# Non-causal attention layers: the engine that issues the store and the read back of the outputs

## The diff under test

The store and the read back of each output chunk (`turn_output`) are issued in GpSimd's program, in a loop over heads and chunks, and no longer in SyncE's. Their semaphores, sizes and access patterns stay the same. GpSimd's second clearing of a mask buffer, with its waits, moves into that loop, ahead of the first chunk of the last head. SyncE's other transfers keep their order.

```diff
--- before.py
+++ after.py
@@ -624,8 +624,6 @@
                     v_loaded = (sem["v_loaded0"], sem["v_loaded1"])
                     a_loaded = (sem["a_loaded0"], sem["a_loaded1"])
                     b_loaded = (sem["b_loaded0"], sem["b_loaded1"])
-                    o_stored = (sem["o_stored0"], sem["o_stored1"])
-                    o_read = (sem["o_read0"], sem["o_read1"], sem["o_read2"], sem["o_read3"])
                     row = (sem["row0"], sem["row1"], sem["row2"], sem["row3"])
                     qk_stored = (sem["qk_stored0"], sem["qk_stored1"], sem["qk_stored2"], sem["qk_stored3"])
 
@@ -667,14 +665,6 @@
                         src = mask_dram[c * QC:(c + 1) * QC].rearrange("(g t) h e -> t h g e", t=GT)
                         for k in range(GT):
                             sp.dma_start(dst[k::GT, :, k * E:(k + 1) * E], src[k]).then_inc(signal, 16)
-
-                    def turn_output(n, c):
-                        sp.wait_ge(sem["o_split"], past["o_split"] + n * NCH + c + 1)
-                        sp.dma_start(o_dram[n, c * QC:(c + 1) * QC, :].rearrange("(t p) d -> p t d", p=P),
-                                     o_hl[:, c % 2]).then_inc(o_stored[c % 2], 16)
-                        sp.wait_ge(o_stored[c % 2], past[f"o_stored{c % 2}"] + 16 * (2 * n + c // 2 + 1))
-                        sp.dma_start(o_rows[n * GT:(n + 1) * GT, c * NG8 // 4:(c + 1) * NG8 // 4, :],
-                                     o_dram[n, c * QC:(c + 1) * QC, :].rearrange("(g t) d -> t g d", t=GT)).then_inc(o_read[c], 16)
 
                     moves(sp, store_qk, load_qk)
                     for s in range(2):
@@ -691,8 +681,6 @@
                         if 1 <= n < H - 1:
                             sp.wait_ge(sem["pv_done"], past["pv_done"] + PV_CREDIT + n * ST)
                             load_values(n + 1)
-                        if n > 0:
-                            turn_output(n - 1, NCH - 1)
                         if 1 <= n <= 3:
                             if n == 1:
                                 sp.wait_ge(sem["mask_zero"], past["mask_zero"] + 1)
@@ -710,11 +698,20 @@
                                 sp.wait_ge(sem["scores_ready"], past["scores_ready"] + (n + 1) * ST)
                                 load_k(n + 2)
                                 load_q(n + 2, NCH - 1, NCH)
-                            turn_output(n, c)
-                    turn_output(H - 1, NCH - 1)
 
                 @block.gpsimd
                 def _(pool):
+                    o_stored = (sem["o_stored0"], sem["o_stored1"])
+                    o_read = (sem["o_read0"], sem["o_read1"], sem["o_read2"], sem["o_read3"])
+
+                    def turn_output(n, c):
+                        pool.wait_ge(sem["o_split"], past["o_split"] + n * NCH + c + 1)
+                        pool.dma_start(o_dram[n, c * QC:(c + 1) * QC, :].rearrange("(t p) d -> p t d", p=P),
+                                     o_hl[:, c % 2]).then_inc(o_stored[c % 2], 16)
+                        pool.wait_ge(o_stored[c % 2], past[f"o_stored{c % 2}"] + 16 * (2 * n + c // 2 + 1))
+                        pool.dma_start(o_rows[n * GT:(n + 1) * GT, c * NG8 // 4:(c + 1) * NG8 // 4, :],
+                                     o_dram[n, c * QC:(c + 1) * QC, :].rearrange("(g t) d -> t g d", t=GT)).then_inc(o_read[c], 16)
+
                     pool.memset(shared[:, 0:4096], 0.0).then_inc(sem["bd_zero"], 1)
                     pool.wait_ge(sem["bd_zero"], past["bd_zero"] + 1)
                     for s in range(2):
@@ -726,9 +723,13 @@
                         pool.wait_ge(sem[f"mix_stored{s}"], past[f"mix_stored{s}"] + 64)
                     pool.wait_ge(sem["consts_set"], past["consts_set"] + 3)
                     pool.memset(shared[:, :], 0.0).then_inc(sem["mask_zero"], 1)
-                    pool.wait_ge(sem["mask_zero"], past["mask_zero"] + 1)
-                    pool.wait_ge(sem["mx_reduced"], past["mx_reduced"] + H * NG - 1)
-                    pool.memset(bd_mask3, 0.0).then_inc(sem["mask_zero"], 1)
+                    for n in range(H):
+                        for c in range(NCH):
+                            if n == H - 1 and c == 0:
+                                pool.wait_ge(sem["mask_zero"], past["mask_zero"] + 1)
+                                pool.wait_ge(sem["mx_reduced"], past["mx_reduced"] + H * NG - 1)
+                                pool.memset(bd_mask3, 0.0).then_inc(sem["mask_zero"], 1)
+                            turn_output(n, c)
 
 
                 @block.tensor
```

## The computation

```python
q = jnp.einsum('btc,hdc->bhtd', x, Wq)
k = jnp.einsum('btc,hdc->bhtd', x, Wk)
...
v = jnp.einsum('bthe,bted->bhtd', mix_v, proj_v)
scores = jnp.einsum('bhid,bhjd->bhij', q * scale, k)
probs = jax.nn.softmax(scores, axis=-1)
attn = jnp.einsum('bhij,bhjd->bihd', probs, v)
...
mask_o = jax.nn.one_hot(sel_o, E, dtype=x.dtype).sum(axis=3)
res = jnp.einsum('bthe,bthd,efd->bthf', mask_o, attn, Wo)
return res.sum(axis=2)
```

```python
x = x + 0.5 * _L0_ffn_ref(_layernorm(x, axis=-1), ...)
x = x + _L0_attn_ref(_layernorm(x, axis=-1), ...)
x = x + 0.5 * _L0_ffn_ref(_layernorm(x, axis=-1), ...)
x = x + 0.5 * _L1_ffn_ref(...)
x = x + _L1_attn_ref(...)
x = x + 0.5 * _L1_ffn_ref(...)
```

## Baseline

| what | us |
|---|---|
| time, median of 3 (4337.72 to 4346.48) | 4344.5 |
| the profiled execution's own time | 4341.89 |
| its span | 4340.2 |
| TensorE matmuls (PE) busy | 3827.9 (88%) |
| VectorE (DVE) busy | 3523.5 (81%) |
| ScalarE (ACT) busy | 3181.4 (73%) |
| GpSimd (POOL) busy | 69.3 (2%) |

### Profiler output for the unedited kernel

How to read it: one execution, slowest core, us unless ns; L and a number is a source line. 1 busy time by engine, 2 the same in 40 slices (tenths; PEclk the granted TensorE clock), 3 DMA queues, 4 the chain that set the end, 5 groups by cost and what they waited for, 6 DMA issues and landing times. The chain is left out here.

```text
span 4340.2 us, 84067 instructions
## 1 busy us (share of the span) xinstructions
PE 3827.9 (88%) x34059; PEld 2478.5 (57%) x34059; DVE 3523.5 (81%) x4934; ACT 3181.4 (73%) x5230; POOL 69.3 (2%) x47
## 2 busy tenths in 40 slices
PE   4479999999999979999999984699999999999777
PEld 2226666666666746656566662256666666666655
DVE  6759999999999748888888847589999999998565
ACT  3369898888989558877788842488889898988322
POOL 0000000000000000000000000000000000000011
PEclk8779999999999979999999987889999999999888
DMA  4852333323232100000000007813332323232200
GB/s 114 224 147 37 49 42 46 41 39 50 39 50 33 18 20 1 2 1 1 1 1 2 1 16 208 227 23 45 44 45 39 51 38 48 39 46 22 58 1 10
DMA packets 578753, 208.41 MB, mean 48 GB/s; under 512 B 495920, under 2 KB 553392, under 8 KB 578368
## 3 DMA queue, kind: packets, MB, share of 16 engines
q1 hardware_dynamic: 578368, 203.04, 25.9%
HBM read 114.72 MB, written 88.08 MB: 47 GB/s over the span
## 5 line engine op out<-in xcount | busy, mean ns | idle before, releaser
L973 DVE TENSOR_TENSOR prob<-prob 128x1024 f16<-128x1024 f32 x1024 | 1348.6, 1365 | 136.0 <-ACT prob L870 131.5
L864 ACT ACTIVATE fold<-psum 128x512 f16<-128x512 f32 x2048 | 1202.0, 610 | 184.5 <-PE psum L753 158.4
L784 PE MATMUL psum<-vpack,prob 128*128 128x129 f16 x8192 | 1137.3, 220 | 46.8 <-DVE prob L973 44.0
L786 PE MATMUL psum<-vpack,prob 128*128 128x129 f16 x8192 | 1133.2, 220 | 0.0
L870 ACT ACTIVATE prob<-psum 128x1024 f32<-128x1024 f32 x1024 | 1050.7, 1031 | 22.4 <-PE psum L767 22.1
L784 PEld LDWEIGHTS psum<-vpack,prob 128*128 128x128 bf16 x8192 | 797.2, 98 | 235.7 <-DVE prob L973 118.9
L786 PEld LDWEIGHTS psum<-vpack,prob 128*128 128x128 f16 x8192 | 802.2, 98 | 205.4 <-issue 1.5
L753 PE MATMUL psum<-qkv 128*128 128x512 f16 x2048 | 799.6, 394 | 68.1 <-ACT fold L864 65.3
L767 PE MATMUL psum<-qkv 65*128 65x512 f16 x2048 | 782.3, 382 | 0.0
L766 PE MATMUL psum<-qkv 128*128 128x512 f16 x2048 | 777.9, 380 | 2.7 <-ACT prob L870 2.5
L959 DVE TENSOR_TENSOR fold<-fold 128x2048 f16<-128x2048 f16 (+2 forms) x768 | 599.0, 780 | 68.9 <-ACT fold L864 51.4
(11 more groups left out here) (216 smaller groups left out, 4323.4 us busy)
## 6 DMA issues: line engine op xcount, KB each, us to landing
qkv<-qk_dram SPq DMA_DIRECT2D x108, 256.0 KB, 4.8
qkv<-qk_dram SPq DMA_DIRECT2D x336, 64.0 KB, 4.2
pv_dram<-arena SPq DMA_DIRECT2D x32, 512.0 KB, 4.4
qk_dram<-fold SPq DMA_DIRECT2D x32, 512.0 KB, 5.3
v_dram<-arena SPq DMA_DIRECT2D x16, 1024.0 KB, 6.8
vpack<-v_dram SPq DMA_DIRECT2D x32, 512.0 KB, 6.9
o_dram<-o_now SPq DMA_DIRECT2D x128, 128.0 KB, 2.2
arena<-o_dram SPq DMA_DIRECT2D x128, 128.0 KB
```

The source lines that it names most:

```text
L784: pe.matmul(o_ps[:, b, 0:2 * D + 1], p_hi(i)[:, cols], v, start=kt == 0 and b % 2 == 0, stop=False, skip_group_check=True)
L786: mm = pe.matmul(o_ps[:, b, 0:2 * D + 1], p_lo(i)[:, cols], v, start=False, stop=kt == NT - 1, skip_group_check=True)
L864: act.activation(fold[:, gr % 2, i % 2, kc * QC:(kc + 1) * QC], work[p % 2], ACT.Copy, scale=1.0 / MAX_UNIT).then_inc(sem["work_copied"], 1)
L973: dve.tensor_tensor(p_lo(i), prob[:, i % PB, :], p_hi(i), ALU.subtract).then_inc(sem["lo_done"], 1)
```

## Timing with the edit

About level: a run takes 0.33% more time than it did.

The changed kernel takes 4354.51 us (median of 7, 4349.49 to 4359.42), the kernel before, on the same chip, 4339.54 us (median of 7, 4337.13 to 4346.48). The ratio is 1.0033, with a 95% interval of 1.0023 to 1.0043: about 15 us slower.

A forecast was written before the change was run, and what follows sets the result against it. The prediction took TensorE to bound the steady heads, with VectorE close behind. Heads at 0 and the two layer ends at 2 to 6 us gave 4344.5 + 5 = about 4350 us, range 4336 to 4398 us.

The forecast's parts named there:

- Steady heads: In the steady heads no engine waits for a transfer, so freeing SyncE's queue of stores and read backs gains 0.
- GpSimd holding up VectorE: In the heads GpSimd's issues stall VectorE 0.66 us a chunk, 84 us, half perhaps hidden: about 4390 us; chance one in five.
- Ends of the layers: At each layer's end GpSimd's two issues at worst double the 3.2 us to TensorE's start: 1 to 3 us a layer.
- The way to the other side: In the heads a freed SyncE loads rows and keys sooner, removing 19 us of TensorE's waits over 32 heads: about 4325 us.

## Review

### Why the prediction was right in direction and too small in size

**Steady heads, a gain of 0: right.** The step said that TensorE sets the pace and waits for no transfer, so a freer SyncE gives nothing. TensorE's busy time in 500 us is 480.56 before and 480.64 after, its waits for VectorE's split are 18.9 and 19.0 us, and those for ScalarE's copies 16.8 both times. SyncE's freed 306.6 us between 500 and 1500 us turned, all but some 20, into longer waits for the maxima and the scores. Over the whole layers the heads show no cost that stands out of the spread between executions: from a layer's norm to its last store the changed kernel took 1463.59 and 1467.42 us (29.15 to 1492.74, 2575.54 to 4042.96), the kernel before 1462.90 and 1462.19 (29.45 to 1492.35, 2573.51 to 4035.70), and two runs whose heads are those of the kernel before 1464.12 to 1468.33.

**GpSimd holding up VectorE: did not happen.** The prediction gave one chance in five to a rival by which GpSimd's issues hold VectorE up, for up to 84 us, half of it hidden, about 4390 us (4344.5 + 42 is 4386.5). VectorE's commonest instruction, its group in the page before and then in the page after (count, busy us, mean ns of one, idle before):

```profile
L973 DVE TENSOR_TENSOR prob<-prob 128x1024 f16<-128x1024 f32 x1024 | 1348.6, 1365 | 136.0 <-ACT prob L870 131.5
```

```profile
L974 DVE TENSOR_TENSOR prob<-prob 128x1024 f16<-128x1024 f32 x1024 | 1348.2, 1364 | 136.2 <-ACT prob L871 132.3
```

The mean is 1365 ns before and 1364 after, with 256 of GpSimd's issues in the span. The Trainium skill (SBUF — State Buffer, "SBUF: two separate sides") has GpSimd's instructions and some forms of VectorE's lock one port pair against each other. In this kernel no cost of that on VectorE's side can be seen; whether descriptors were made late for it no run here shows.

**Ends of the layers, 1 to 3 us each: the mis-sized term, 7.33 and 7.50 us measured.** The prediction said that GpSimd would at worst double the 3.2 us from the last store's issue to TensorE's next block. Those 3.20 us became 10.53, in three parts:

| first layer, us | before | changed | more |
|---|---|---|---|
| last store's issue to the read back's issue | 2.24 | 4.27 | 2.03 |
| the read back's issue itself | 0.29 | 0.83 | 0.54 |
| from there to TensorE's first product | 0.67 | 5.43 | 4.76 |

The main cause of the 15 us is the third part: the engines leave this block of instructions for the next one together, and they do so only when the last transfer that GpSimd issued has landed. For a transfer of SyncE's they do not wait. The last read back lands 5.1 us after its issue, at 1502.1 us, and TensorE starts at 1503.27; in the second layer it lands 5.4 us after, at 4052.5, and TensorE starts at 4053.62. With SyncE as the issuer TensorE started 0.96 us after the issue (1494.59 to 1495.55). The trace has no landing of SyncE's read backs, but no store of SyncE's in that kernel was followed by its read back in under 1.95 us, so a landing within 0.96 us is unlikely.

TensorE is not waiting for rows that it needs. At that point it needs only the first chunk's, whose read back was issued at 1461.85 us. And in the second layer the next block also begins with a load of SyncE's, ahead of which its program has no wait. It is held up as long as TensorE. The kernel before, then the changed one:

```profile
4037.89 0.29 SPq L676 DMA_DIRECT2D arena<-o_dram  x1
4038.68 0.36 SPq L1457 DMA_DIRECT2D o_now<-in_L_ffn_gate_b  x1
```

```profile
4047.10 0.83 POOL L712 DMA_DIRECT2D arena<-o_dram  x1 [3.35 <-DMA o_dram<-o_now]
4053.44 0.35 SPq L1458 DMA_DIRECT2D o_now<-in_L_ffn_gate_b  x1
```

Both times it comes 0.18 us ahead of TensorE's first product. So what waits is the end of GpSimd's part of the block; which of its instructions does has no row. The landings of GpSimd's last read back, by its line, first and second layer:

```profile
DMA to landing us min/median/max: 5.1/5.1/5.1
```

```profile
DMA to landing us min/median/max: 5.4/5.4/5.4
```

Inside a block GpSimd does not wait for them. Its timeline in the last head of the first layer has a memset right behind a read back's issue:

```profile
1446.34 0.83 POOL L712 DMA_DIRECT2D arena<-o_dram  x1 [2.36 <-DMA o_dram<-o_now]
1447.16 3.53 POOL L731 MEMSET fold<- 128x4096 f16 x1
```

The issue ends at 1446.34 + 0.83 = 1447.17 us, and the memset starts at 1447.16, while the median read back lands 5.7 us after its issue.

Four runs show the cause from different sides (the kernel before took 4338.29 us beside them). With only the last chunk of each layer on GpSimd, 4 of 256 transfers, the kernel took 4353.77 us, a ratio of 1.0038. With all but the last chunk on GpSimd it took 4345.06, a ratio of 1.0014. And with every store and read back on SyncE, but an unneeded copy of 2.3 MB issued by GpSimd at the last split, TensorE started 9.10 and 9.08 us after the last store's issue and not 3.20, each time about 0.5 us after that copy had landed. With the last read back alone on SyncE, TensorE's start came 1.09 us after its issue and not 6.26, and the kernel took 4345.12 us.

Of the first part, 2.03 us, GpSimd's longer issue explains 0.41 (0.78 us, where SyncE's took 0.37). The rest goes with the read back of the chunk before, which is still in flight when the last store is issued. In the changed kernel that read back is issued at 1490.44 and takes 6.1 us, to 1496.5; the last store, issued at 1492.74, lands 4.0 us later, at 1496.7. With the last store and read back of each layer put back on SyncE, the store still landed at 1493.01 + 4.1 = 1497.1, just after GpSimd's read back at 1490.98 + 6.0 = 1497.0. In all six ends where GpSimd had issued the read back of the chunk before (two each of the changed kernel, of that run, and of the one with only the last read back on SyncE), the last store landed 0.1 to 0.2 us after it. That agrees with the Trainium skill (DMA: Bandwidth & Descriptors, "Queues, rings and completion order"), by which a transfer's signal is written by each DMA engine only after that engine's earlier writes, across its queues. By that rule GpSimd's slow read backs delay SyncE's signals as well.

No run took only that earlier read back away, so this part is argued from the six coincidences. A read back of GpSimd's is also not needed for a late store. With only the last chunk on GpSimd, the second layer's store was issued 1.28 us after a read back of SyncE's and landed in 4.2 us, the first layer's 3.30 us after one and landed in 2.6. And in the kernel before, the time from a store's issue to its read back's went up to 4.15 us in the heads, with the last read back more than 8 us ago.

**The sum.** 5 us were forecast from 4344.5 us, 15 measured from 4339.54. The likeliest outcome was put within 0.2%, at 0.49; slower by more than that, which came (0.33%), had 0.42. The direction came from the right place, the two ends, but for a part of the reason only: two slower issues were in the sum, the wait for a landing was not. That the forecast of 4350 lies just 4.5 us below the measured 4354.5 is luck, as its base of 4344.5 was 5 us above the later median. So is in part that 4354.5 lies inside the range, 4336 to 4398: the range was kept wide for the port, which cost nothing, and with the 2 to 6 us of the ends alone it would have stopped at 4350.5.

**The way to the other side, 4325 us: did not happen.** The prediction took a sixth off TensorE's 35.7 us of waits, which it read as those of about ten heads. Loads issued sooner took nothing off them: 18.9 + 16.8 us became 19.0 + 16.8. The stretch they were read from, 500 to 1500 us, has 55 stores at four a head, so nearly 14 heads, and the same sixth would have been some 14 us and not 19.

### What to carry to other kernels

Before transfers are moved to GpSimd, look at where its program's block ends: in this kernel its last transfer's landing was paid in full there, though nobody needed the data yet, while the block's end did not wait for the same transfer on SyncE. The last transfers ahead of such an end belong on SyncE, and it is worth a look whether a slow read back is still in flight when a store with a waiting reader is issued. And a queue whose transfers no engine waits for has nothing to give: a freed issuer only waits elsewhere.

### What the runs showed of the hardware that was not expected

- The end of a block waited for GpSimd's transfers to land: 5.1 to 8.3 us after their issue in six ends, with TensorE starting 0.5 to 1.2 us later. It did not wait for SyncE's.
- The same store lands later through GpSimd: 128 KB in 2.7 us (median) against 2.2 through SyncE, and its issue takes 0.78 us against 0.37. The read back took 5.7 us in the median through GpSimd; no view has it for SyncE.
- GpSimd's transfers move in far fewer packets. The queues in the page before, and then after:

```profile
q1 hardware_dynamic: 578368, 203.04, 25.9%
```

```profile
q1 hardware_dynamic: 444224, 169.47, 20.3%
q0 software_dynamic: 16384, 33.83, 4.6%
```

  SyncE's queue lost 578,368 - 444,224 = 134,144 packets, and GpSimd's has 16,384 for the same 256 transfers. The engines' share hardly moved (25.9% to 20.3 + 4.6 = 24.9%), and the steady heads, 900 to 1400 us, ran no faster.
- Stretches between the two ends shift by up to 5 us between executions: the layer norm ahead of the third layer starts 1037.3 us after that ahead of the second one before (1536.18 to 2573.51), and 1032.4 us after it in the changed kernel (1543.19 to 2575.54), though the change touches nothing between them. The mean granted clock of the first 184 us of that stretch was 0.85 (1536 to 1720 us) before and 0.90 (1543 to 1727 us) in the changed kernel, that is a different share of the time at 2.4 GHz. One trace's span therefore can't price a change of 5 us; the stretch that the change acts on can.
